# Attention with a split narrow block: the value sums of a pair's first key block move behind the fourth score of the next pair

### Which function is being tuned?

```python
q = (x @ Wq).reshape(B, T, H, Dh)      # T = 2048, H = 16, Dh = 32; k and v likewise
scores = jnp.einsum('bthd,bshd->bhts', q, k)
scores = scores * jnp.tril(jnp.ones((T, T)))
attn = jax.nn.softmax(scores / T ** 0.5, axis=-1)
out = jnp.einsum('bhts,bshd->bthd', attn, v)
```

### What was edited?

The value sums of half 0 of pair p - 1 are issued directly after the fourth score of pair p, between two wide products. Those of half 1 stay where they were, behind the eighth score and ahead of the probability sums. No operation is added, and no wait in any other engine's program changes.

```diff
                     for u in plan[p][q]:
                         use_side(u)
                     take_scores(p, q // HG, q % HG)
+                    if q == HG - 1 and p >= 1:
+                        tops(p - 1, 0)
                 for u in plan[p][2 * HG]:
                     use_side(u)
                 if p >= 1:
-                    tops(p - 1, 0)
                     tops(p - 1, 1)
                 for u in plan[p][2 * HG + 1]:
                     bottoms(u)
```

### What does the profiler show before the change?

How to read it: one execution, slowest core, us unless ns; L and a number is a source line. 1 busy time by engine, 2 the same in 40 slices (tenths; PEclk the granted TensorE clock), 3 DMA queues, 4 the chain that set the end, 5 groups by cost and what they waited for, 6 DMA issues and landing times. The chain is left out here.

```text
span 3317.7 us, 67360 instructions
## 1 busy us (share of the span) xinstructions
PE 3147.6 (95%) x24876; PEld 2144.0 (65%) x24876; DVE 2278.5 (69%) x5629; ACT 1489.6 (45%) x3153; POOL 1971.2 (59%) x1527
## 2 busy tenths in 40 slices
PE   7999999899999999999999999999999994699997
PEld 6888888556666666666665666666666651188886
DVE  5344342787777787777777777778777741278888
ACT  2222222355555565555565555555555551011111
POOL 0000000567777776777777767776777673079999
PEclk9999999799999999999999999999999997899999
DMA  5455454623333242233332422333314114154542
GB/s 183 173 188 182 174 195 160 134 61 98 83 79 88 59 109 73 70 97 80 82 89 56 111 72 70 99 79 83 87 54 104 40 34 146 65 195 167 186 156 92
DMA packets 254357, 360.99 MB, mean 109 GB/s; under 512 B 54452, under 2 KB 91316, under 8 KB 253544
## 3 DMA queue, kind: packets, MB, share of 16 engines
q1 hardware_dynamic: 254056, 357.00, 36.5%
HBM read 219.00 MB, written 134.75 MB: 107 GB/s over the span
## 5 line engine op out<-in xcount | busy, mean ns | idle before, releaser
L868 ACT ACTIVATE probs<-ps_scores 128x512 f32<-128x512 f32 (+3 forms) x2560 | 1182.4, 543 | 894.6 <-PE ps_scores L921 846.2
L714 POOL TENSOR_TENSOR probs<-probs 128x1024 f32<-128x1024 f32 (+2 forms) x640 | 1231.4, 1945 | 345.6 <-PE ps_top L976 345.6
L940 PE MATMUL ps_side<-k_stack,q_stack 96*128 96x512 f32 (+3 forms) x2560 | 978.3, 396 | 41.4 <-DVE nm_lo L779 15.7
L767 DVE TENSOR_REDUCE maxima<-ps_side 128x1 f32<-128x512 f32 x1536 | 991.6, 683 | 20.7 <-PE ps_side L940 10.1
L921 PE MATMUL ps_scores<-q_stack,k_stack 98*128 98x512 f32 (+3 forms) x2560 | 944.2, 386 | 8.5 <-ACT probs L868 7.2
L940 PEld LDWEIGHTS ps_side<-k_stack,q_stack 96*128 96x128 f32 x2560 | 489.9, 192 | 265.3 <-DVE maxima L767 102.2
L921 PEld LDWEIGHTS ps_scores<-q_stack,k_stack 98*128 98x128 f32 x2560 | 480.4, 189 | 161.5 <-ACT probs L868 71.1
L976 PE MATMUL ps_top<-probs,v_in 128*32 128x512 f32 (+3 forms) x5120 | 538.1, 538 | 0.0
L764 DVE CUSTOM_DVE_ANT_0 ps_side<-ps_side,mask_qk 128x128 f32<-128x128 f32 (+3 forms) x1024 | 496.8, 495 | 24.1 <-PE ps_side L940 15.0
L988 PEld LDWEIGHTS ps_side<-probs,one_of 128*32 128x32 f32 x9216 | 261.7, 111 | 161.9 <-issue 125.2
L988 PE MATMUL ps_side<-probs,one_of 128*32 128x128 f32 x9216 | 314.5, 275 | 8.8 <-POOL probs L714 8.8
(11 more groups left out here) (163 smaller groups left out, 3670.8 us busy)
## 6 DMA issues: line engine op xcount, KB each, us to landing
qk_scr<-qk_out SPq DMA_DIRECT2D x128, 512.0 KB, 2.8
q_stack<-qk_scr SPq DMA_DIRECT2D x192, 256.0 KB, 5.9
k_stack<-qk_scr SPq DMA_DIRECT2D x192, 256.0 KB, 4.6
x_in<-in_L_attn_x SPq DMA_DIRECT2D x32, 1024.0 KB, 10.1
att_scr<-att_out SPq DMA_DIRECT2D x64, 512.0 KB, 3.0
attT<-att_scr SPq DMA_DIRECT2D x32, 1024.0 KB, 8.0
v_scr<-v_out SPq DMA_DIRECT2D x64, 256.0 KB, 2.0
v_in<-v_scr SPq DMA_DIRECT2D x16, 1024.0 KB, 5.7
```

Of the source, the lines that this page charges most:

```text
L714: pool.tensor_tensor(probs[:, one, hs, w0:CH], probs[:, one, hs, w0:CH], probs[:, other, hs, w0:CH], ALU.add).then_inc(pair_summed, 1)
L767: nc.vector.tensor_reduce(to, scores, AX.X, ALU.max).then_inc(side_read, 1)
L868: nc.scalar.activation(probs[:, probs_buffer(p, half), h, w0:CH], ps_scores[:, n % BANKS, w0:CH], ACT.Exp, scale=SCALE).then_inc(probs_rea ...
L940: nc.tensor.matmul(ps_side[:, u.bank, 0:width], q_stack[0:QK_ROWS, c, h, tb * P:(tb + 1) * P], k_stack[0:QK_ROWS, par, h, sc * CH:sc * CH ...
```

### How fast was the old version?

| What | Measured |
|---|---|
| time before, median of 3 | 3316.95 us (3316.11 to 3317.35) |
| the profiled execution: time, span | 3319.45 us, 3317.7 us |
| busy in the window 700 to 1200 us: TensorE, VectorE, ScalarE, GpSimd | 491.07, 387.64, 290.72, 364.19 us of 500 |
| granted TensorE clock in that window | 1.00 |
| exponentials (L868), mean of one | 543 ns |
| full-width maxima (L767), mean of one | 683 ns |
| additions of the halves on GpSimd (L714), mean of one | 1945 ns, two a pair |
| value-sum matmul records (L976), whole span | 5120, 16 a pair |
| value-sum matmul records (L976), 700 to 2600 us | 4576, so 286 pairs |

### Did it help?

The edit hardly moved the run time (+0.29%).

The kernel takes 3325.93 us, median of nine runs (3324.11 to 3327.15), against 3316.95 us before in the same session. The ratio is 1.0029, with a 95% interval of 1.0019 to 1.0039: 9 us slower. The profiled execution of after has a span of 3325.1 us, and its granted TensorE clock in the attention is 1.00, as before.

The account below looks back on a forecast made before the run. The prediction took TensorE's own order, held up by waits, to set the attention's pace; 80 us of passages less 120 us of waits gave 40 us less, 3280 us, with a range of 3235 to 3340 us.

Parts of the forecast that it names:

- The rival named in it: Attention: VectorE's total work, not its bunching, makes the waits; some 40 us relieved against 80 us, about 3,357 us; slower: 0.31.
- the share that the prediction took: TensorE's waits in the attention: the split takes away about two thirds of them, 120 us.
- 80 us of passages: Added changes from wide to narrow products and back in each of 319 pairs, 0.25 us a pair.
- 120 us of waits: TensorE's waits late in a pair's wide part, expected to go because both readers can empty their banks meanwhile.
- 188 us over the stage: TensorE weight loads' waits for VectorE's maxima, ScalarE's exponentials and the maxima's low part; 168 us in the 1,900 us window.
- no new wait for the moved sums' probabilities: Moved value sums: they need the pair before's probabilities, long ready, so no new wait was expected.

### Why was the prediction wrong?

**The outcome and its main cause.** The kernel became 9 us slower, 1.0029 of the time before, where 40 us faster was forecast. Splitting the block of narrow products (32 columns, four heads side by side) adds a passage from wide to narrow products and one back in every pair. Measured from one product's start to the next, less the distance of undisturbed products, these passages cost TensorE 106 us, 0.34 us a pair. Its waits, mainly those for VectorE's maxima and ScalarE's exponentials, which the split was to shorten, shrank by only 98 us, a little spacing between products included.

Timed runs bear this out. With maxima and exponentials shortened, so that there is less waiting to relieve, the kernel before took 3210.57 us and the changed kernel 3281.75 us, 71 us more. By the starts the passages cost 106 us in this pair too; 25 us of them fall into a wait for GpSimd's additions that only the shortened kernel before has, and some 14 us are won back between wide products.

**The mechanism was right on both sides.** The prediction set off passages against shorter waits, and both appeared. The rival named in it, that VectorE's total work sets the waits and only a fifth can be relieved (3,357 us), did not hold. Shortening both readers' work saved the kernel before 104 us (3314.74 less 3210.57), or about 129 us with the 25 us of the new wait; in the changed kernel about 42 us of waits for them were left (104 + 9 - 71). So two thirds went, the share that the prediction took. It gave no ground for that share, and that it came out is in part luck.

**The step that failed: the size of both terms.** The prediction's sum was 80 us of passages less 120 us of waits. By the starts it is 106 us less 98 us. The passages were taken 26 us too small and the relief 22 us too large, and the two errors point the same way.

*The waits.* The prediction added up the idle time of the weight loads, 188 us over the stage, and took two thirds. What the two readers really held up was about 129 us. The idle time of a weight load is not TensorE's loss in full, since the product before it may still be at work. The kernel before shows this in its weight loads:

```profile
2105.80 0.19 PEld L940 LDWEIGHTS ps_side<-k_stack,q_stack 96*128 96x128 f32 x1 [0.53 <-DVE maxima L767]
2105.91 0.19 PEld L921 LDWEIGHTS ps_scores<-q_stack,k_stack 98*128 98x128 f32 x1
2106.40 0.19 PEld L940 LDWEIGHTS ps_side<-k_stack,q_stack 96*128 96x128 f32 x1 [0.30 <-DVE maxima L767]
```

and in the products that belong to them:

```profile
2105.14 0.44 PE L921 MATMUL ps_scores<-q_stack,k_stack 98*128 98x512 f32 x1
2105.80 0.50 PE L940 MATMUL ps_side<-k_stack,q_stack 96*128 96x512 f32 x1 [0.23 <-DVE maxima L767]
2106.14 0.40 PE L921 MATMUL ps_scores<-q_stack,k_stack 98*128 98x512 f32 x1
2106.40 1.10 PE L940 MATMUL ps_side<-k_stack,q_stack 96*128 96x512 f32 x2
```

The load at 2105.80 was idle for 0.53 us before, and the product came 0.66 us after the last, 0.43 us late; the next one was 0.11 us late. The load at 2106.40 was idle for 0.30 us, and its product came 0.26 us after the last, 0.03 us late. Idle times of both kinds went into the 188 us in full. Between 700 and 2600 us they add up to 168 us; the products behind these loads came 82 us late in all, and the products next to them another 43 us. In addition, 34.7 us of the 168 us was the wait for the low part of the maxima, a chain over TensorE, ScalarE and VectorE, which the split did not shorten (41.4 us after; by the starts, 30 us of late products before and 34 us after).

*The passages.* The prediction assumed 0.25 us a pair: 0.19 us at the two edges of the narrow block, read from the trace, and 0.06 us for draining, a size that no row gave. The edges took 0.19 us a pair. What was too small is the rest: the value sums, up to the block behind them, took 530.4 us in place of 484.1 us, 0.15 us a pair. A block of 512 columns took 1.74 us whole, and 1.00 and 0.88 us in two parts; one of 256 and 128 columns took 0.67 us whole, and 0.57 and 0.24 us in two parts. It is 0.14 us either way. The Trainium skill, page "TensorEngine Tiling (Array Packing)", section "Key Properties", says that a change of tiling mode drains the TensorE. The 0.14 us agree with that, but no run here tells draining from another cause in them.

**The place** is not at fault: with the same sums behind the seventh score in place of the fourth, the kernel took 3323.87 us, the same ratio to the kernel before, with 105 us of passages and 99 us less of waits and spacing. The prediction that no new wait for the moved sums' probabilities would arise held: behind a score of 512 columns the value sums start 0.33 us later in the median, as the whole block did before.

**What stays open.** Whether the waits shrank because the moved sums gave the readers time, or because the passages themselves did, was not told apart. A split without a passage wasn't tried.

### What carries over to other kernels?

Before moving narrow products between wide ones, price each change of array shape from the starts in the trace (here 0.34 us for both edges and the longer stretch of the narrow products together) and multiply by how often it comes. That price stayed between 99 and 107 us in all four comparisons of one extra block (115 us for a second one), while the waits that it may fill are limited and shrink with each further split (49 us net for the first extra block, 71 us for the next, both with short maxima). Price waits of TensorE by the distances from start to start, less the undisturbed distance, not by the idle time of its weight loads. A cheap test of what waits are worth is to lighten the readers and time it; look in its trace for a new wait, such as the 25 us for GpSimd here, before taking the saving as the whole.

### What did the runs show of the hardware that was not expected?

The place of the break hardly mattered: value sums behind the fourth and behind the seventh of eight scores gave 3325.93 and 3323.87 us and shortened waits and spacing by 98 and 99 us.

Cutting a block of narrow products in two cost the same 0.14 us beyond the edges whether its products had 512 columns or 256 and 128 (1.74 against 1.00 + 0.88 us, 0.67 against 0.57 + 0.24 us).

The wait that the profile names for a weight load can grow while the engine named gets faster: 107.9 us with maxima of 684 ns, 127.6 us with maxima of 288 ns and short exponentials. In the trace of the changed kernel, all 249 loads of a wide product directly behind value sums start within 0.01 us of their product, so the idle time before them counts the value sums too.
